# Separate semaphores for stacked operands and values, and another order of transfers at block ends

**Profiler page.** One profiled execution on the slowest core, in us unless ns is written; L12 is line 12 of the kernel. 1 busy time (PEld: TensorE's weight loads), 2 busy tenths in 40 slices (PEclk: granted clock), 3 DMA queues, 4 the chain that ended last, 5 costly groups with the idle time before them and its releaser, 6 DMA issues.

```text
span 2302.6 us, 45880 instructions
## 1 busy us (share of the span) xinstructions
PE 2188.5 (95%) x17416; PEld 863.9 (38%) x17416; DVE 2083.3 (90%) x2798; ACT 2074.9 (90%) x1907; POOL 324.1 (14%) x199
## 2 busy tenths in 40 slices
PE   6889889999999999999999999999999999989897
PEld 3433333444344343444333433333333334333232
DVE  6789889999999999999998999999899999889897
ACT  4499999999999999999999998999999999989893
POOL 0010001111111111111111111111111111111021
PEclk9999999999999999999999999999999999999999
DMA  5544325554345553544555453555434555354342
GB/s 183 174 115 111 103 79 156 151 157 137 113 140 159 158 158 113 165 129 130 169 151 164 112 143 120 162 150 166 127 109 143 155 150 147 111 160 127 102 145 89
DMA packets 373400, 318.62 MB, mean 138 GB/s; under 512 B 83085, under 2 KB 296221, under 8 KB 373177
## 3 DMA queue, kind: packets, MB, share of 16 engines
q1 hardware_dynamic: 372680, 314.06, 47.2%
q0 software_dynamic: 496, 1.60, 0.2%
HBM read 176.55 MB, written 138.13 MB: 137 GB/s over the span
## 4 chain that ended last, share of the span: by engine, by line
PE 56%; ACT 19%; DVE 12%; issue 10%; SPq 1%; DMA 1%; DVEq 0%; ACTq 0%; POOL 0%
PE pM L320 21%; PE pU L240 12%; PE pO L252 12%; ACT root L565 8%; ACT root L571 8%; PE pZ L268 6%; DVE root L908 3%; DVE root L903 2%; PE pM L310 2%; ACT qk L592 2%; PE pM L293 1%; DVE kx L779 1%; PE pM L296 1%; DVE xn L737 1%; ACT o_s L577 0%
## 5 line engine op out<-in xcount | busy, mean ns | idle before, releaser
L565 ACT ACTIVATE root<-pU 128x1024 f32<-128x1024 f32 x1008 | 1017.3, 1038 | 87.2 <-PE pU L240 83.2
L571 ACT ACTIVATE root<-root 128x2048 f32<-128x2048 f32 x512 | 988.4, 1931 | 54.3 <-DVE root L903 54.3
L903 DVE TENSOR_SCALAR root<-root 128x2048 f32<-128x2048 f32 (+1 forms) x512 | 650.5, 1270 | 71.6 <-ACT root L565 71.6
L240 PE MATMUL pU<-QS,KS 100*128 100x512 f16 x2048 | 614.3, 382 | 35.7 <-ACT root L565 27.4
L908 DVE TENSOR_TENSOR root<-root 128x2048 f32<-128x2048 f32 x256 | 582.9, 2277 | 2.1 <-ACT root L571 2.0
L252 PE MATMUL pO<-root,VX 128*32 128x512 f32 x4096 | 501.5, 604 | 7.4 <-DVE o_s L893 4.5
L1076 POOL TENSOR_TENSOR sqr<-qk 128x512 f32<-128x512 f32 x112 | 206.4, 1843 | 1143.9 <-ACT qk L592 1057.9
L240 PEld LDWEIGHTS pU<-QS,KS 100*128 100x128 f16 x2048 | 177.1, 98 | 377.0 <-issue 143.3
L268 PE MATMUL pZ<-root,ones 128*32 128x512 f32 x2048 | 268.6, 596 | 16.6 <-DVE root L908 16.6
L252 PEld LDWEIGHTS pO<-root,VX 128*32 128x32 f32 x4096 | 104.8, 109 | 278.3 <-issue 196.4
L320 PE MATMUL pM<-Wqh,xT 128*128 128x512 f16 x512 | 172.9, 383 | 12.1 <-DVE xT L742 7.4
(11 more groups left out here) (188 smaller groups left out, 2219.1 us busy)
## 6 DMA issues: line engine op xcount, KB each, us to landing
v_d<-v_o SPq DMA_DIRECT2D x64, 264.0 KB, 2.1
k_d<-kx SPq DMA_DIRECT2D x64, 264.0 KB, 2.1
KT<-k_d SPq DMA_DIRECT2D x64, 264.0 KB
VX<-v_d SPq DMA_DIRECT2D x64, 264.0 KB
xts<-in_x SPq DMA_DIRECT2D x32, 512.0 KB, 4.7
xT_d<-xT SPq DMA_DIRECT2D x64, 256.0 KB, 2.0
QS<-qh_d SPq DMA_DIRECT2D x128, 128.0 KB
KS<-kh_d SPq DMA_DIRECT2D x128, 128.0 KB
```

Of the source, the lines that this page charges most:

```text
L240: mm = pe.matmul(pU[:, col:col + HALF], KS[i][:, h, j * P:(j + 1) * P], QS[i][:, h, half * HALF:(half + 1) * HALF], start=True, stop=True)
L565: act.activation(root[:, q % RING, cols], pU[:, cols], ACT.Square).then_inc(squared, 1)
L571: act.activation(root[:, q % RING, :], root[:, q % RING, :], ACT.Sqrt).then_inc(rooted, 1)
L903: v.tensor_scalar(root[:, q % RING, cols], root[:, q % RING, cols], CS * CS, CS * CS, ALU.max, ALU.subtract).then_inc(clamped, 1)
```

**Old kernel.**

| what | value |
|---|---|
| median of 3 runs | 2296.81 us (2295.22 to 2297.49) |
| profiled execution, its own time | 2304.41 us |
| its span | 2302.6 us |
| busy PE / ScalarE / VectorE | 2188.5 (95%) / 2074.9 (90%) / 2083.3 (90%) us |
| granted TensorE clock, mean | 0.991 |
| chain that ended last | PE 56%, ACT 19%, DVE 12%, issue 10%, DMA 1% |
| SyncE's queue, waiting at line 1155 for `kl_d<-feats` | 25.3 us in 8 waits, longest 4.8 us |
| `shares<-rz_d`, from issue to landing, in 360 to 400 us | 4.0 us |

**Task.**

```python
B, N, DM, H = (1, 1024, 512, 16)          # the input x is (8, 1024, 512); split_heads gives head size 32
xn = _layernorm(x, axis=-1)
x = x + _L0_attn_ref(xn, Wq, Wk, Wv, Wo) + _L0_ffn_ref(xn, kernel, bias, a, b)
# attention
q, k, v = split_heads(x @ Wq.T), split_heads(x @ Wk.T), split_heads(x @ Wv.T)
q_norm_sq, k_norm_sq = jnp.sum(q * q, -1, keepdims=True), jnp.sum(k * k, -1)[:, :, None, :]
diff_sq = jnp.maximum(q_norm_sq + k_norm_sq - 2.0 * qk, 0.0)
denom = jnp.maximum((1.0 - q_norm_sq) * (1.0 - k_norm_sq), 1e-06)
cosh_arg = jnp.maximum(1.0 + 2.0 * diff_sq / denom, 1.0)
distance = jnp.where(cosh_arg > 1.0, jnp.arccosh(cosh_arg), 0.0)
out = softmax(-distance) @ v              # heads joined again, then @ Wo.T
# feed-forward
y = x @ simulate_quantize_int4(kernel) + bias + (x @ a) @ b
```

**Patch.** The eight transfers into `QS` and `KS` count on the old semaphore, the two into `KT` and `VX` on a new one. Distances wait for the first alone; the value sums at the first query of each half, and the key sums, wait for the second. At the end of a block, `load_raw` is issued one step later, behind `store_feat`.

```diff
+        values_loaded = [[sem(f"values{i}{h}") for h in range(2)] for i in range(2)]
...
-        STACK, KV_LOADS = 10 * 16, 16 * 16
+        STACK, VALUES, KV_LOADS = 8 * 16, 2 * 16, 16 * 16
...
# sum_v
+                if p % 2 == 0 and j in (0, TPB):
+                    pe.wait_ge(values_loaded[p // 2 % 2][j // TPB], (p // 4 + 1) * VALUES)
                 for h in range(G4):
...
# keys
-                pe.wait_ge(stack_loaded[p // 2 % 2][1], (p // 4 + 1) * STACK)
+                for h in range(2):
+                    pe.wait_ge(values_loaded[p // 2 % 2][h], (p // 4 + 1) * VALUES)
...
# load_stack
+                values = values_loaded[grp % 2][half]
                 rows = batch * N + half * HALF
                 if grp:
                     sy.wait_ge(kv_made, grp)
                 sy.dma_start(KT[:, half * TPB:(half + 1) * TPB, :],
-                             k_d[...].rearrange("(j p) d -> p j d", p=P)).then_inc(loaded, 16)
+                             k_d[...].rearrange("(j p) d -> p j d", p=P)).then_inc(values, 16)
                 sy.dma_start(VX[i][:, half * TPB:(half + 1) * TPB, :],
-                             v_d[...].rearrange("(j p) (h d) -> p j h d", p=P, h=G4)).then_inc(loaded, 16)
+                             v_d[...].rearrange("(j p) (h d) -> p j h d", p=P, h=G4)).then_inc(values, 16)
...
# SyncE's behind
                 if k == 13 and last_of_block:
                     store_rz((o + 1) // TPB, (o + 1) // TPB)
-                    load_raw(o + 1, (o + 1) // TPB)
...
                 if k == 14 and not even and n < NT:
                     store_feat(n)
+                if k == 14 and last_of_block:
+                    load_raw(o + 1, (o + 1) // TPB)
```

More of the change, by code:

```diff
@@ L1162, in load_stack @@
                 sy.dma_start(KT[:, half * TPB:(half + 1) * TPB, :],
-                             k_d[rows:rows + HALF, g * KW:(g + 1) * KW].rearrange("(j p) d -> p j d", p=P)).then_inc(loaded, 16)
+                             k_d[rows:rows + HALF, g * KW:(g + 1) * KW].rearrange("(j p) d -> p j d", p=P)).then_inc(values, 16)
                 sy.dma_start(VX[i][:, half * TPB:(half + 1) * TPB, :],
-                             v_d[rows:rows + HALF, g * G4 * HW:(g + 1) * G4 * HW].rearrange("(j p) (h d) -> p j h d", p=P, h=G4)).then_inc(loaded, 16)
+                             v_d[rows:rows + HALF, g * G4 * HW:(g + 1) * G4 * HW].rearrange("(j p) (h d) -> p j h d", p=P, h=G4)).then_inc(values, 16)
             def store_att(p):
```

**Outcome.** Run time stayed within half a per cent, down by 0.27%.

The changed kernel takes 2290.99 us (median of 11 runs, 2287.70 to 2296.32) against 2296.81 us before (median of 11, 2295.02 to 2301.99): a ratio of 0.9973, 95% interval 0.9964 to 0.9981, so some 6 us less.

What follows compares the result with a forecast made beforehand. TensorE, ScalarE and VectorE, each over 90% busy, were taken to bound the kernel by turns at the distances and roots. Terms of -0.5 + 1 us gave about +0.5 us, read as no change: 2297 us, between 2291 and 2302.

Steps and rivals of the forecast that it cites:

- the split and the earlier loads: Distances' waits on transfers: splitting the semaphore and storing the halves earlier take about 0.5 us off the path.
- fast case: Seven batch boundaries: waits this trace lacks may occur in other executions, a few microseconds, giving about 2291 us.
- the shares: Batch boundary shown: loads behind four stores land at about 1194.8, VectorE multiplies at 1196.10, in time by about 1.3 us.
- TensorE gets 64 further waits in the value sums and 32 in the key sums: Value and key sums: 96 added waits at 51 ns, 4.9 us if all hold TensorE up; about a fifth, 1 us, taken.
- slow case: All 96 waits on the path and shares a microsecond late at several block ends: 2296.8 + 4.9 + 3, about 2304 us.

**Why the prediction was wrong.**

The forecast was no change, 2297 us, between 2291 and 2302; the kernel took 2290.99 us, 0.27% less.

**The main cause.** The change makes the kernel faster by where it puts TensorE's code, and not by any transfer. Code comes in blocks of 256 instructions. The key sums, 128 short products with their weight loads in every second period, use up 256 in 1.28 us; where a block ended shortly before them, the next ended inside them, and TensorE stood still until about 2.6 us after its code had been asked for. The kernel before lost 7.7 us so, in five stalls of its trace; the changed kernel lost 1.0 us in one. The wait instruction that the split adds in every second period moves the block ends. With a wait that holds nothing up added in that place to the kernel before, and nothing else changed, it took 2292.08 us, a ratio of 0.9976 (0.9965 to 0.9986); with such a wait at another place of the period, 0.9972 (0.9959 to 0.9984). The change itself has 0.9973. Nor is it the waits as such: 13 small matmuls at the head of the changed kernel, which keep the added waits and move its blocks back under the key sums, brought six stalls of 8.5 us and 2304.01 us (of the 13.0 us more, 7.5 are stalls and 4.0 were there by the first period).

The Trainium skill, "Runtime: NRT & Kernel Launch", section "Instruction fetch mechanics", says that code is refilled in 16 KiB blocks of 256 instructions and that the cost of crossing a block is mostly hidden. On the block the trace agrees (139 packets of 16,384 bytes, stalls a multiple of 256 instructions apart, to within one); on the cost the measurement decides: up to 1.74 us at a crossing in the key sums.

**Right: the transfers are worth next to nothing.** The prediction allowed 0.5 us for the split and the earlier loads. The new order alone gave a ratio of 1.000 (0.999 to 1.001). The split with the old order took 2291.61 us, the same within the noise as the 2292.08 us of the kernel before with an idle wait. The wait of the distances for the values did vanish, but it was only 0.4 to 1.6 us, once, in the traces that have it; at the batch boundaries, where the change aims, the traces before and after keep step within 0.3 us (at the last only after 1.0 us lost and 0.8 regained).

**Luck: the fast case.** The prediction's fast case was about 2291 us, from waits at batch boundaries that other executions might have. The measured time came out there by another mechanism.

**Right at the boundary shown, and closer elsewhere than thought: the shares.** The prediction had them in time by 1.3 us. At that boundary VectorE did not wait for them, though the queue took 2.4 us for the stores where 3.3 were counted, and 3.2 us for the loads where 2.4 were. In the whole run VectorE waited for shares once, 1.5 us, after the change, and five times, 3.2 us, with the order alone; neither shows in a time.

**The step that failed: "TensorE gets 64 further waits in the value sums and 32 in the key sums", counted as 96 x 51 ns at most and then as 1 us of cost.** The 96 waits did come in, but not as 96 instructions: wait instructions that hold two waits grew from 11 to 75 in the trace, so that only 32 instructions were added (45880 to 45912), 1.6 us at the most. And the term had the wrong sign, since the instructions were priced by their own time alone. Their place in the instruction stream was left out, and it took away 6.8 us of stalls between the two traces (7.73 to 0.95). The row that held this, five waits of the key sums for "issue", 7.7 us in all, stood in the list of TensorE's waits from which the prediction took its rows; the prediction has no term for it. (Its slow case, 2296.8 + 4.9 + 3, adds up to 2304.7 and not 2304; nothing hangs on that.)

**Why it holds for most of the run.** Two periods are 1107 instructions of TensorE before and 1108 after. From one period to the sixth behind it, the beginning of the key sums moves against the blocks by 3 x 1107 = 13 x 256 - 7 before, and by 3 x 1108 = 13 x 256 - 4 after. Take the number of their first instruction modulo 256, in periods 8, 14 and so on to 50: before, it runs down to 208, into the stretch from 180 to 229 where blocks ran out; after, it stops at 233, and the next such row, from period 12 on, begins at 173. A fixed shift does not do that: seven small matmuls at the head of the kernel before took the five stalls away and brought three others, at 540, 746 and 950 us, and the ratio was 0.9999 (0.9990 to 1.0008).

**What stays open.** A block at risk does not run out in every execution: the kernel before with only the order changed showed one of its five stalls in a profiled execution of 2291.61 us, among runs of 2291.61 to 2300.79 us; and the key sums of period 62 begin at 190 before and at 221 after, inside the stretch at risk, and lost nothing in either trace. What decides when a block is asked for was not found. So 7.7 us is what one trace lost, not the mean, and that trace, of an execution of 2304.41 us, is longer than each of the 67 timed executions of the kernel before (2290.36 to 2302.53 us). With the seven matmuls at the head of the kernel before, the trace lost only 2.8 us to stalls, and the median gained nothing; that is not explained. No instruction other than a wait was put into the periods themselves. Of the 13.3 us between the two profiled spans, 9.2 us are the four jumps in the key sums (1.9 us of that at a granted clock of one half), 2.6 us a granted clock at half in period 0 that some of the other traces have and others lack, and 1.5 us were not followed up.

**What to carry to other kernels.**

Where a list of waits shows a busy engine waiting for "issue" in the middle of products that need no semaphore, count its instructions: gaps that lie a multiple of 256 apart were here the engine running out of code, and edits of its program, even a wait that is always met, brought and removed them. Before crediting a small gain to the thing that an edit was meant for, run the old kernel with an idle instruction in the same place. Very short instructions in one long row (here 256 in 1.28 us) were the places at risk.

**What was not expected of the hardware.**

- In all eight traces every stall that the list of waits shows in the key sums ended 2.2 to 2.8 us after a code transfer of 16,384 bytes had begun; the packets themselves took 0.9 to 1.4 us.
- A stall of 1.7 us with a product engine at rest (0.01 us busy between 1422.70 and 1424.40 us) was followed by a granted clock of 0.50, 1.2 of 2.4 GHz, between 1426 and 1429 us, and the trace lost as much again there. The other stalls of that trace had no such fall behind them.
- 13 matmuls of 1x1 give 26 weight loads and 26 products in the trace.
